# Counts added as logarithms to 24 of 64 turned score tiles of an indexed cross attention

## The edit

For heads 1 of each group, and heads 3 at key tiles 0 and 2 (24 of 64 tiles), the count enters before the exponential: the logarithm of the count (with a small floor, and a penalty of about -1e30 where the count is zero) is kept as a high and a low float32r part and is added into the score bank by two identity matmuls, ahead of the score matmul. ScalarE's exponential of such a bank writes the probabilities directly, with no buffer e and no step on VectorE. The logarithms are made once, after the counts, by ScalarE (Ln, Relu, a rounding copy) and GpSimd (two subtractions for each key tile); the first weighing waits for them. GpSimd prepares three more small constants at the start. Some early weights are moved so that the two parts, each 128 x 4 x 512, share their memory.

```diff
+LOG_FLOOR, LOG_PENALTY = 2.0 ** -30, 5e28
+
+
+def by_logarithm(t, n):
+
+    return n == 1 or (n == 3 and t % 2 == 0)
+
+
+def weighed_before(k):
+
+    return sum(not by_logarithm(j // HG % NT, j % HG) for j in range(k))
...
+        log_high, log_low = (sb(f"log_{k}", [P, NT, T], F32R) for k in ("high", "low"))
...
-        probs_ready = signal("probs_ready", NH * NT)
+        probs_ready = signal("probs_ready", weighed_before(NH * NT))
...
+        def tile_free(eng, b, tile):
+
+            if tile >= 2:
+                before, at = divmod(tile - 2, NT)
+                if at < NT - 1:
+                    eng.wait_ge(tile_attended.sem, tile_attended.at(b, before * (NT - 1) + at + 1))
+                else:
+                    done = plan[("attn", before)]
+                    eng.wait_ge(done.full, done.at(b))
...
+            def finish_logs():
+                for t in range(NT):
+                    pool.wait_ge(penalty_made, t + 1)
+                    pool.tensor_tensor(probs[:, t, :], probs[:, t, :], probs[:, NT + t, :], ALU.subtract)\
+                        .then_inc(log_summed, 1)
+                for t in range(NT):
+                    pool.wait_ge(log_high_ready, t + 1)
+                    pool.tensor_tensor(log_low[:, t, :], probs[:, t, :], log_high[:, t, :].bitcast(F32), ALU.subtract)\
+                        .then_inc(logs_ready, 1)
...
+            def make_logs(n):
+                act.wait_ge(consts, CONSTS)
+                act.wait_ge(ones_in, 16 * NG)
+                for r in (CR - 2, CR - 1):
+                    f = plan[("cnt", r)]
+                    act.wait_ge(f.read, f.at(n))
+                for t in range(NT):
+                    act.activation(probs[:, t, :], cntT[:, t, :], ACT.Ln, bias=log_bias[:, 0:1]).then_inc(log_made, 1)
+                for t in range(NT):
+                    act.wait_ge(log_made, t + 1)
+                    act.activation(probs[:, NT + t, :], probs[:, t, :], ACT.Relu, bias=log_bias[:, 1:2],
+                                   scale=-LOG_PENALTY).then_inc(penalty_made, 1)
+                for t in range(NT):
+                    act.wait_ge(log_summed, t + 1)
+                    act.copy(log_high[:, t, :], probs[:, t, :]).then_inc(log_high_ready, 1)
...
-                            if k >= AHEAD:
-                                act.wait_ge(probs_ready.sem, probs_ready.at(b, k - AHEAD + 1))
-                            act.activation(e[:, k % AHEAD, :], f.ap[:, :], ACT.Exp).then_inc(f.read, 1)
+                            if by_logarithm(t, n):
+
+                                if k < HG:
+                                    act.wait_ge(logs_ready, NT)
+                                tile_free(act, b, k // HG)
+                                act.activation(probs[:, k % (2 * HG), :], f.ap[:, :], ACT.Exp).then_inc(f.read, 1)
+                            else:
+                                w = weighed_before(k)
+                                if w >= AHEAD:
+                                    act.wait_ge(probs_ready.sem, probs_ready.at(b, w - AHEAD + 1))
+                                act.activation(e[:, w % AHEAD, :], f.ap[:, :], ACT.Exp).then_inc(f.read, 1)
...
+                if by_logarithm(t, n):
+                    return
                 f = plan[("sT", g * HG + n, t)]
                 dve.wait_ge(f.read, f.at(b))
-                if k >= 2 * HG and n == 0:
-
-                    before, tile = divmod(k // HG - 2, NT)
-                    if tile < NT - 1:
-                        dve.wait_ge(tile_attended.sem, tile_attended.at(b, before * (NT - 1) + tile + 1))
-                    else:
-                        done = plan[("attn", before)]
-                        dve.wait_ge(done.full, done.at(b))
-                dve.scalar_tensor_tensor(out=probs[:, k % (2 * HG), :], in0=e[:, k % AHEAD, :], scalar=1.0,
+                if k == 0:
+                    dve.wait_ge(logs_ready, NT)
+                if n == 0:
+                    tile_free(dve, b, k // HG)
+                dve.scalar_tensor_tensor(out=probs[:, k % (2 * HG), :], in0=e[:, weighed_before(k) % AHEAD, :], scalar=1.0,
                                          in1=cntT[:, t, :], op0=ALU.min, op1=ALU.mult).then_inc(probs_ready.sem, 1)
...
+                logged = by_logarithm(t, n)
+                if logged:
+                    if g == 0 and t == 0 and n == 1:
+                        pe.wait_ge(logs_ready, NT)
+                    for part in (log_high, log_low):
+                        pe.matmul(f.ap[:, :], ident_r[:, :], part[:, t, :], start=(part is log_high), stop=False)
                 pe.matmul(f.ap[:, :], k_stacks[g // 2][:, n, t * P:(t + 1) * P], q_stacks[g][:, n, :],
-                          start=True, stop=True).then_inc(f.full, 1)
+                          start=not logged, stop=True).then_inc(f.full, 1)
...
-                pe.wait_ge(probs_ready.sem, probs_ready.at(b, (g * NT + t + 1) * HG))
+                pe.wait_ge(probs_ready.sem, probs_ready.at(b, weighed_before((g * NT + t + 1) * HG)))
+                read(b, *(("sT", g * HG + n, t) for n in range(HG) if by_logarithm(t, n)))
```

More of the change, by code:

```diff
@@ L195, in front_half, with first_sb @@
             keep[k] for k in ("ident", "ident_bf", "ctxT", "x2", "wqkv", "sim", "gate_sig"))
-        gate_pack = sb("gate_pack", [P, 2 * DC * SS + 2])
+        with ExitStack() as first_ctx:
+            def first_sb(name, shape, dt=F32):
+                return first_ctx.enter_context(nc.sbuf_tensor(name, shape, dt))
+            gate_pack = first_sb("gate_pack", [P, 2 * DC * SS + 2])
+            wcT = first_sb("wcT", [SS, D])
+            woutT_g = first_sb("woutT_g", [P, DC, D])
+            out_row = first_sb("out_row", [P, D])
+            d_row = first_sb("d_row", [P, D])
+            wdT = first_sb("wdT", [P, DC, LAT])
+            wupT = first_sb("wupT", [LAT, 2 * D])
+            ones_r = first_sb("ones_r", [2, T], F32R)
+        log_high, log_low = (sb(f"log_{k}", [P, NT, T], F32R) for k in ("high", "low"))
         wgT, wbT = (gate_pack[:, k * DC * SS:(k + 1) * DC * SS].rearrange("p (c n) -> p c n", c=DC) for k in range(2))
[L198 to L201, removed]
         wqT = sb("wqT", [P, DC, D])
-        wdT = sb("wdT", [P, DC, LAT])
-        wupT = sb("wupT", [LAT, 2 * D])
         woT = sb("woT", [P, DC, D])
@@ L211, in front_half @@
         ones_sq = sb("ones_sq", [P, P])
-        ones_r = sb("ones_r", [2, T], F32R)
+        ident_r = sb("ident_r", [P, P], F32R)
+        log_bias = sb("log_bias", [P, 2])
         with ExitStack() as early_ctx:
@@ L335, in front_half @@
         mstacked = [signal(f"max_stacked{g}", MAX_DMAS) for g in range(NG)]
-        probs_ready = signal("probs_ready", NH * NT)
+        probs_ready = signal("probs_ready", weighed_before(NH * NT))
+        log_made = sem("log_made")
+        penalty_made = sem("log_penalty_made")
+        log_summed = sem("log_summed")
+        log_high_ready = sem("log_high_ready")
+        logs_ready = sem("logs_ready")
         tile_attended = signal("tile_attended", NG * (NT - 1))
@@ L401, in front_half @@
         staged = [x.rearrange("p (e h) -> p e h", e=E_) for x in (*keep["spare"], *free, *keep["early"])]
-        CONSTS, CLEARED = 8, 3
+        CONSTS, CLEARED = 11, 3
         SPLIT_AT = (0, 1, 6, 8, 10, 12)
@@ L493, in _ @@
             pool.memset(ones_sq[:, :], 1.0).then_inc(consts, 1)
+            pool.tensor_copy(ident_r[:, :], ident[:, :]).then_inc(consts, 1)
+            pool.memset(log_bias[:, 0:1], LOG_FLOOR).then_inc(consts, 1)
+            pool.memset(log_bias[:, 1:2], -LOG_PENALTY).then_inc(consts, 1)
             pool.memset(v1[:, :, :, :], 0.0).then_inc(consts, 1)
@@ L542, in attend @@
                     .then_inc(sim_root, 1)
+                finish_logs()
             sections(pool, prepare, start, attend)
@@ L616, in prepare @@
                         counted(n, rounds)
+                    make_logs(n)
                 yield
+            def make_logs(n):
[13 more added lines that the diff above has]
+                    act.copy(log_high[:, t, :], probs[:, t, :]).then_inc(log_high_ready, 1)
             def chunk_high(b, c, k):
```

## The computation

```python
B, NQ, NKV, K = (2, 256, 512, 64)
D, H, LAT = (256, 16, 128)
q = (x_q @ W_q.T).reshape(b, nq, H, HD)
c_kv = x_kv @ W_kv_down.T
c_sel = c_kv[jnp.arange(b)[:, None, None], indices]
kv = (c_sel @ W_kv_up.T).reshape(b, nq, K, 2, H, HD)
k = kv[:, :, :, 0]
v = kv[:, :, :, 1]
scores = jnp.einsum('bqhd,bqkhd->bqkh', q, k) * SCALE
attn = jax.nn.softmax(scores, axis=2)
out = jnp.einsum('bqkh,bqkhd->bqhd', attn, v).reshape(b, nq, d)
return out @ W_out.T
```

## Baseline

| | |
|---|---|
| median of 3 runs | 398.01 us (395.65 to 400.1) |
| profiled execution | 400.45 us |
| span of its slowest core, the one shown | 398.7 us (others 387.9 to 393.7) |
| busy in the span: TensorE, VectorE, ScalarE, GpSimd | 306.8, 302.5, 147.3, 76.4 us |
| mean granted TensorE clock of that core | 0.821 of full |
| weighings (VectorE, line 885) | 64, 42.1 us |
| exponentials (ScalarE, line 663) | 64, 34.5 us |
| turned scores (TensorE, line 1123) | 64, 29.5 us |
| probabilities by values (TensorE, line 1134) | 128, 19.3 us |
| a GpSimd subtraction of 128x1024 fp32 (line 1434) | 2394 ns |

### Its profile

How to read it: one execution, slowest core, us unless ns; L and a number is a source line. 1 busy time by engine, 2 the same in 40 slices (tenths; PEclk the granted TensorE clock), 3 DMA queues, 4 the chain that set the end, 5 groups by cost and what they waited for, 6 DMA issues and landing times. The chain is left out here.

```text
span 398.7 us, 4857 instructions; the slowest of 8 cores (387.9 to 398.7 us)
## 1 busy us (share of the span) xinstructions
PE 306.8 (77%) x1539; PEld 220.9 (55%) x1540; DVE 302.5 (76%) x885; ACT 147.3 (37%) x293; POOL 76.4 (19%) x90
## 2 busy tenths in 40 slices
PE   0588398888786969739999999997994959579813
PEld 0346268334332423429999756996984648255502
DVE  6399971889999987975775588977989677783562
ACT  0203145007354657223224333846462312654200
POOL 7315204000000000030375401252000001520020
PEclk9999575558989887975799999998997597955856
DMA  6807439300030300006045001760000000000000
GB/s 109 223 14 104 56 51 125 91 2 0 17 93 3 104 3 1 1 13 199 1 143 165 10 2 41 141 160 2 2 0 0 2 0 0 0 0 2 1 0 26
DMA packets 24913, 18.98 MB, mean 48 GB/s; under 512 B 6616, under 2 KB 22552, under 8 KB 24888
## 3 DMA queue, kind: packets, MB, share of 16 engines
q1 hardware_dynamic: 23336, 18.25, 20.8%
q10 hardware_dynamic: 1552, 0.42, 1.0%
HBM read 15.13 MB, written 0.26 MB: 39 GB/s over the span
## 5 line engine op out<-in xcount | busy, mean ns | idle before, releaser
L885 DVE SCALAR_TENSOR_TENSOR probs<-e,cntT 128x512 f32<-128x512 f32 x64 | 42.1, 681 | 4.3 <-ACT e L663 4.3
L860 DVE CUSTOM_DVE_ANT_0 bank<-bank,mask 128x512 f32<-128x512 f32 x64 | 43.3, 695 | 2.1 <-PE bank L1110 2.1
L663 ACT ACTIVATE e<-bank 128x512 f32<-128x512 f32 x64 | 34.5, 599 | 22.8 <-PE bank L1123 16.9
L1110 PE MATMUL bank<-k_stack,q_stack 128*128 128x512 f32 x64 | 34.4, 578 | 7.9 <-DVE mx L860 7.9
L1123 PE MATMUL bank<-q_stack,k_stack 128*128 128x512 f32 x64 | 29.5, 502 | 6.0 <-ACT e L663 3.8
L1110 PEld LDWEIGHTS bank<-k_stack,q_stack 128*128 128x128 f32 x64 | 15.2, 244 | 23.0 <-DVE mx L860 20.3
L1123 PEld LDWEIGHTS bank<-q_stack,k_stack 128*128 128x128 f32 x64 | 13.2, 216 | 24.3 <-issue 11.4
L1882 PE MATMUL bank<-e_w_high,wqkv_high 128*128 128x256 f32 x64 | 19.2, 300 | 7.1 <-DVE wqkv_low L1705 7.1
L1882 PE MATMUL bank<-wqkv_high,e_nT_high 128*128 128x384 f32 x64 | 23.9, 374 | 0.0
L1882 PE MATMUL bank<-wqkv_low,e_nT_high 128*128 128x384 f32 x64 | 23.3, 364 | 0.0
L1882 PE MATMUL bank<-wqkv_high,e_nT_low 128*128 128x384 f32 x64 | 23.2, 362 | 0.0
(11 more groups left out here) (378 smaller groups left out, 790.6 us busy)
## 6 DMA issues: line engine op xcount, KB each, us to landing
room<-in_L_ffn_w_dram SPq DMA_DIRECT2D x8, 512.0 KB, 3.8
q_stack<-wqkv_high SPq DMA_DIRECT2D x12, 128.0 KB, 5.6
k_stack<-wqkv_high SPq DMA_DIRECT2D x8, 128.0 KB, 5.7
room<-in_L_ffn_k_proj_dram SPq DMA_DIRECT2D x2, 512.0 KB, 5.2
m_fw_raw<-in_L_ffn_o_proj_dram SPq DMA_DIRECT2D x1, 1024.0 KB, 7.0
m_fw_raw<-in_L_attn_w2T_dram SPq DMA_DIRECT2D x1, 1024.0 KB
ft<-in_xT_dram SPq DMA_DIRECT2D x1, 512.0 KB, 10.8
x<-in_x_dram SPq DMA_DIRECT2D x1, 512.0 KB, 12.7
```

Source lines behind the costliest of these rows:

```text
L663: act.activation(e[:, k % AHEAD, :], f.ap[:, :], ACT.Exp).then_inc(f.read, 1)
L860: dve.tensor_tensor_reduce(f.ap[:, :], f.ap[:, :], mask[:, i, :], 1.0, TINY, ALU.add, ALU.max, mx[:, i, hd:hd + 1]).then_inc(f.read, 1)
L885: dve.scalar_tensor_tensor(out=probs[:, k % (2 * HG), :], in0=e[:, k % AHEAD, :], scalar=1.0, in1=cntT[:, t, :], op0=ALU.min, op1=ALU.mult ...
L1110: pe.matmul(f.ap[:, :], q_stacks[g][:, hd % HG, i * P:(i + 1) * P], k_stacks[g // 2][:, hd % HG, :], start=True, stop=True).then_inc(f.ful ...
```

## Timing with the edit

Faster: a run takes 0.64% less time than it did.

The changed kernel takes 396.22 us (median of 20 runs) beside 399.13 us for the kernel before (20 runs): a ratio of 0.9936, with a 95% interval of 0.9915 to 0.9958. It is faster by 0.6% (2.9 us between the medians), about half of the 5.5 us that were forecast. Medians count every execution; ratios compare only those in which neither die of the chip (four cores each) lagged at a lower clock. The profiled execution shows core 3, the slowest, with a span of 394.2 us.

What follows compares the result with a forecast made beforehand. VectorE was taken as the limit from 90 to 142 us, TensorE as the busier engine from 142 to 163. 398 - 7 + 1 = 392 us; the prediction was 392.5 us, range 387.5 to 399 us.

Steps and rivals of the forecast that it cites:

- 15 weighings of 0.6 us go, about 7 us gained while maxima run: From 90 to 142 us VectorE sheds 15 weighings, 9 us; waits between it and an about equally busy TensorE leave 7 gained.
- 1 us lost in the part of the attention without maxima: From 142 to 163 us nine weighings go, but 18 matmuls (4 us) come to TensorE, the busier engine: 1 us lost.
- Making the logarithms is off the path: Before the first weighing at 90 us: ScalarE's 12 passes fit its 16.15 us idle; GpSimd's subtractions end near 83 us.
- 398 - 7 + 1: Whole kernel: 398 us, less 7 gained in the first stretch, plus 1 lost in the second, gives 392 us.
- The way to a slower kernel, about 402 us with the score banks held by matmuls at half clock: In the attention, 48 matmuls of 0.46 us, 22 us, make TensorE set the pace; slower by over 1% had chance 0.12.

## Afterwards

### Why half of the forecast gain came

- **The main cause of the measured outcome.** The change saves 6.1 us in the attention (81.0 to 74.8 us, means over eight cores), and about 3.5 us come back behind it, 2.3 of them in the next stage (the soft experts), where no instruction was changed. There TensorE's clock is at half when the first dense matmuls begin. Before the change it was back at full 3.3 to 3.8 us later on six of eight cores; after it only three cores are so early, and five get it back 12.4 to 12.8 us later. A late core takes about 4 us longer for that stage (67.5 us beside 63.6). Three more late cores make 1.5 of the 2.3 us; about 0.9 is another drop of the clock, to 0.81 (1.9 us on three cores and 1.6 on a fourth, over eight cores). With 26 idle-time matmuls that hold the clock up across the gap, the changed kernel took 0.9815 (0.9765 to 0.9866) of the kernel before, where without them it takes 0.9936 (0.9915 to 0.9958), and that stage took 63.4 us on the mean, with neither a late core nor a drop to 0.81. By the Trainium skill, "TensorE: Matmul & The Clock Gate", section "What's actually happening", the default state is throttled and activity releases it; the traces of the changed kernel agree: 0.50 across the gap without filler, 1.00 with it.

- **How far this goes for the slowest core, which is what the time counts.** In both profiled executions the slowest core was a late one, so that between these two (393.7 us would be the next slowest before, instead of 398.7) the late return cancels: there 6.6 us were saved, 1.9 came back by the drop to 0.81 and 1.6 in the last part. That more late cores lengthen the kernel's time is shown by the runs: with 1.1 us of delay on VectorE the kernel before went from two late cores to five and took 1.0108 (1.0054 to 1.0162) of its time, 2 to 6 us. How the time that came back divides between the late return and the drop to 0.81 over many executions is open, as each kernel was profiled once.

- **"15 weighings of 0.6 us go, about 7 us gained while maxima run": right, 1 us too much.** From the first weighing to the negation of the last group's maxima the kernel took 53.1 us before and 47.0 after: 6.0 us. With the weighings gone but without the identity matmuls it took 45.0 us. So VectorE's relief was worth 8.0 us there and TensorE's added matmuls took 2.0 back: the two engines did become about equal (TensorE busy 47.59 of 52 us, VectorE 47.11).

- **"1 us lost in the part of the attention without maxima": the cost right, the gain missing.** The rest of the attention took 27.9 us before and 27.8 after. Without the identity matmuls it took 26.2 us on the cores with an undisturbed clock. The added matmuls cost 1.6 us there, but the nine weighings that go were worth 1.7, where nothing was credited for them.

- **"Making the logarithms is off the path": right.** The logarithms were ready at 80.8 us on the profiled core, 8 us ahead of the first weighing, and the first weighing came at the same time in both kernels (88.1 and 88.0 us, means).

- **The step that failed is the sum, 398 - 7 + 1.** Its two terms, 7 us gained and 1 lost, make 6, and the attention saved 6.1 us; that they come out so well together is partly luck, as each was off by 1 us, in opposite directions (6.0 gained, 0.1 more gained). The sum took all that follows as unchanged. The missing term is +3.5 us, 2.3 of it the clock in the experts, and the rows to suspect it stood in the profile before: a clock of 0.5 to 0.7 in the slices from 170 to 200 us, and a next stage that begins with dense matmuls.

- **The way to a slower kernel, about 402 us with the score banks held by matmuls at half clock, did not come.** The clock was 0.99 in the attention, above the 0.91 before; the dips that the kernel before shows there are gone, also in the run without the identity matmuls. The working given for it doesn't hold either: 22 us of matmul against 11 idle, 9 saved and 3 idle leave 1 us to spare, and not 4 lost.

- **Why the return is late: shown as a pattern, not explained.** In six kernels profiled without filler, on all 46 cores whose clock fell from full, late and early part by how long after the fall the dense matmuls begin. Those at 7.51 to 8.65 us and at 11.0 to 11.3 us got the clock back 11.8 to 13.0 us after they began; those at 6.9 to 7.44 us and at 8.68 to 10.2 us after 2.8 to 5.0 us. Of these cores 30 gave the pattern and 16 were run after it, to try it. A shorter attention moved most cores from the good distance (9.8 to 10.2 us) to the bad one (7.7 to 8.1). A denser TensorE ahead of the gap is not needed: with 1.7 us of pure delay on VectorE added to the changed kernel and TensorE's work left as it was, all eight cores were early and the stage fell from 66.9 to 63.7 us; with 1.1 us of delay in the kernel before, five of eight became late and the kernel took 1.0108 (1.0054 to 1.0162) of its time. What in the chip makes these distances is open.

- **What stays open.** Of the 3.5 us, 1.1 lie behind the experts. This last part took 148.7 to 151.0 us on the mean of the cores in the eight kernels profiled, none of which changes it, and no run isolates what sets it. The longest, 151.0 us, has two cores that ran some 90 us of it at 0.81 of the clock. Whether a held clock would also speed up the kernel before is open: the same 26 matmuls put there did not hold it, two of eight cores were late again, and the time stayed (1.0009, 0.9966 to 1.0051).

### What to carry to other kernels

When a change shortens a stage that ends in a gap of TensorE, look at the granted clock behind the gap, core by core, before and after: a late return cost 4 us here, as much as two thirds of what the change saved. Matmuls of no use in a gap of 6.6 us kept the clock and took the changed kernel from 0.9936 of the kernel before to 0.9815; in the kernel before the same matmuls did not keep it and changed nothing, so look in the trace whether they do. When a delay or a saving of a few us moves the time by more than itself, or the other way, suspect where a stage begins against the clock before suspecting the stage.

### What the runs showed of the hardware

A third state of TensorE's clock was not expected. In the changed kernel all four cores of die 0 ran about 15 us of the experts at 0.81 of full clock (core 3 below, columns as for the stretches of the attention); the three of them that also had the late return took 69.3 to 69.5 us for that stage, the two late cores of the other die 67.5 and 68.1. Two cores of the other die were at 0.81 for under 5 us, and so were two in the kernel before for 5 us.

```profile
198.00:206.00 8.00, 8.00 (x44) 7.96 (x43) 4.00 (x7) 3.31 (x5) 5.38 (x3) 0.81 0.44 131
```

The Trainium skill, "TensorE: Matmul & The Clock Gate", section "Seeing it yourself", tells of a peak-current limiter at 13/16 of the clock for a whole die once three of its cores run dense matmuls. The level agrees (0.81). The extent agreed on die 0 here, but not always: in the run without identity matmuls only two of the four cores of die 1 were at 0.81 through 40 us of the attention (33.28 and 34.16 us of TensorE's work on the others became 37.59 and 37.64), and their attention took 74.6 instead of 71.3 us. There the measurement decides. What set it off in one execution and not in another no run shows.

```profile
core 5: us, PE busy (x) PEld busy (x) DVE busy (x) ACT busy (x) POOL busy (x), PEclk, DMA share, GB/s
90.00:130.00 40.00, 34.16 (x166) 15.93 (x165) 39.83 (x104) 25.47 (x48) 0.00 (x0) 1.00 0.20 54
...
core 6: us, PE busy (x) PEld busy (x) DVE busy (x) ACT busy (x) POOL busy (x), PEclk, DMA share, GB/s
90.00:130.00 40.00, 37.59 (x165) 17.85 (x163) 39.45 (x104) 25.09 (x46) 0.00 (x0) 0.81 0.21 54
```

The other surprise is the spread of the clock's return, 2.8 to 5.0 or 11.8 to 13.0 us behind the same first matmuls with nothing between, and that it repeats: the distance from the clock's fall to the first dense matmul sorts all 46 cores, 16 of them run after the pattern had been read off.
